# Attention of a decoder pair: outputs copied out of PSUM by ScalarE, the query mask added by TensorE, maxima scores in pairs of row groups

## The edit

Three things change. After step 1 of the next body ScalarE copies denominators and outputs from the two PSUM banks to SBUF; VectorE works from there, and the first product waits for the copies alone. The query mask, split in two parts as the key mask is, is added in PSUM by two more matmuls with the identity for each bank, and VectorE takes all four maxima of a bank by one reduction. The maxima scores of two banks, from two row groups, are issued together at eight of the steps in the place of one or two banks at twelve.

```diff
-            TWO_MAXIMA = (6, 7, 9, 10)
...
+            PAIR_STEPS = (0, 2, 4, 5, 6, 7, 9, 10)
...
-            def sq_tensor(self, pe, b, par, k):
...
+            def sq_tensor(self, pe, b, par, m):
...
+                pe.wait_ge(self.sqread, 16 * b + 2 * m + 2)
+                if m == 0:
+                    pe.wait_ge(self.mask_lo, 2 * b + 2)
+                for k in (2 * m, 2 * m + 1):
+                    own = ps[:, k % 2, :].rearrange("p (j w s) -> p j w s", j=2, w=2)[:, :, 0, :]
+                    for n, part in enumerate((mq_hi, mq_lo)):
+                        pe.matmul(own, ident_r[:], part[:, par, :].unsqueeze(1).to_broadcast([P, 2, TOK]),
+                                  start=(n == 0), stop=False, skip_group_check=True)
                 for j in range(2):
-                    mm = pe.matmul(ps[:, k % 2, 256 * j:256 * j + 256], QT[rows, par, g0 + j, :],
-                                   KAT[rows, par, g0 + j, :, :], start=True, stop=True)
-                mm.then_inc(self.sq, 1)
+                    for k in (2 * m, 2 * m + 1):
+                        r, g0 = self.max_heads(k)
+                        rows = slice(32 * r, 32 * r + 32)
+                        mm = pe.matmul(ps[:, k % 2, 256 * j:256 * j + 256], QT[rows, par, g0 + j, :],
+                                       KAT[rows, par, g0 + j, :, :], start=False, stop=True, skip_group_check=True)
+                        if j == 1:
+                            mm.then_inc(self.sq, 1)
...
             def pv_tensor(self, pe, b, par, k):
...
-                        pe.wait_ge(self.osteps, self.OSTEPS * b)
+                        pe.wait_ge(self.evac, 2 * b)
...
+            def evacuate_scalar(self, act, b):
+
+                act.wait_ge(self.pv, 4 + 16 * (b + 1))
+                if not isinstance(b, int) or b > 0:
+                    act.wait_ge(self.ol, b)
+                act.wait_ge(self.qkl, 2 * b + 6 if not isinstance(b, int) or b < NSEQ - 2 else 2 * NSEQ)
+                act.copy(DEN, ps[:, 4:6, C:2 * C]).then_inc(self.evac, 1)
+                act.copy(O12, ps[:, 4:6, 0:C]).then_inc(self.evac, 1)
...
+                        if k == 1 and out:
+                            self.evacuate_scalar(act, b - 1)
...
             def sq_vector(self, dve, b, par, k):
...
-                dve.tensor_reduce(MX[:, r, part, 1, at:at + 2], bank.rearrange("p (j w s) -> p j w s", j=2, w=2)[:, :, 1, :],
-                                  AX_X, ALU.max)
-                for j in range(2):
-                    ins = dve.tensor_tensor_reduce(bank[:, 256 * j:256 * j + P], bank[:, 256 * j:256 * j + P],
-                                                   mask_q_sb[:, par, :], 1.0, LOWEST, ALU.add, ALU.max,
-                                                   MX[:, r, part, 0, at + j:at + j + 1])
-                ins.then_inc(self.sqread, 1)
+                dve.tensor_reduce(MX[:, r, part, :, at:at + 2].rearrange("p w j -> p j w"),
+                                  ps[:, k % 2, :].rearrange("p (j w s) -> p j w s", j=2, w=2), AX_X, ALU.max
+                                  ).then_inc(self.sqread, 1)
...
             def out_vector(self, dve, b, part):
...
-                if part == 0:
-                    dve.wait_ge(self.pv, 4 + 16 * (b + 1))
-                    for a in range(2):
-                        dve.reciprocal(O12[:, a], ps[:, 4 + a, C:2 * C]).then_inc(self.osteps, 1)
...
+                if part < 2:
+                    dve.wait_ge(self.evac, 2 * b + 1)
+                    dve.reciprocal(DEN[:, part], DEN[:, part]).then_inc(self.osteps, 1)
+                if part == 2:
+                    dve.wait_ge(self.evac, 2 * b + 2)
                     dve.wait_ge(self.osteps, done + 2)
-                    dve.tensor_tensor(o1, ps[:, 4, 0:C], o1, ALU.mult).then_inc(self.osteps, 1)
+                    dve.tensor_tensor(o1, o1, DEN[:, 0], ALU.mult).then_inc(self.osteps, 1)
...
                 def body(b, par, out, maxima, front, stats_ahead):
-                    for k in range(16):
+                    for m in range(8):
                         if maxima:
-                            self.sq_vector(dve, b + 1, 1 - par, k)
-                        if k == 1 and out:
+                            for k in (2 * m, 2 * m + 1):
+                                self.sq_vector(dve, b + 1, 1 - par, k)
+                        if m == 0 and out:
                             self.out_vector(dve, b - 1, 0)
+                        if m == 1 and out:
                             self.out_vector(dve, b - 1, 1)
-                        if k == 2 and out:
                             self.out_vector(dve, b - 1, 2)
```

More of the change, by code:

```diff
@@ L178, in program @@
             O12 = T2[:].rearrange("p a h d -> p a (h d)")
+            DEN = T1[:].rearrange("p a h d -> p a (h d)")
             KAT = sc("ka_t", [P, 2, QUADS, 2, TOK], F32R)
@@ L184, in program @@
             MXT = sc("max_t", [P, TOK], F32R)
-            mask_q_sb = sc("mask_q", [P, 2, TOK])
+            mq_hi = sc("mask_q_hi", [P, 2, TOK], F32R)
+            with ExitStack() as raw:
+                mq_raw = sb_in(raw)("mask_q_raw", [P, 2, TOK])
+            mq_lo = sc("mask_q_lo", [P, 2, TOK], F32R)
             mask_raw = sc("mask_raw", [P, 2, TOK])
@@ L794, in program, with pair_beside @@
             FX, FQK, FV, FA, FQT0, FQT1, FKT0, FAT0, FKT1, FAT1 = range(10)
-            TWO_MAXIMA = (6, 7, 9, 10)
-            def maxima_beside(self, step):
-                first = step + sum(s < step for s in self.TWO_MAXIMA)
-                return [] if step > 11 else list(range(first, first + 1 + (step in self.TWO_MAXIMA)))
+            PAIR_STEPS = (0, 2, 4, 5, 6, 7, 9, 10)
+            def pair_beside(self, step):
+                return [self.PAIR_STEPS.index(step)] if step in self.PAIR_STEPS else []
             def products_beside(self, step):
@@ L825, in __init__ @@
                 self.ol = sem("at_ol")
+                self.evac = sem("at_evacuated")
                 self.setup, self.vdone = sem("at_setup"), sem("at_values")
@@ L887, in masks_sync @@
             def masks_sync(self, sp, b, par):
-                sp.dma_start(mask_q_sb[:, par, :], mask_q[b]).then_inc(self.mask_in[par], 16)
+                sp.dma_start(mq_raw[:, par, :], mask_q[b]).then_inc(self.mask_in[par], 16)
                 sp.dma_start(mask_raw[:, par, :], mask_k[b]).then_inc(self.mask_in[par], 16)
@@ L920, in body @@
                         sp.wait_ge(self.sqread, 2 + 16 * (b + 1))
-                        sp.wait_ge(self.mask_lo, b + 1)
+                        sp.wait_ge(self.mask_lo, 2 * b + 2)
                         self.masks_sync(sp, b + 2, par)
@@ L1011, in turn_tensor @@
                     mm.then_inc(self.mdone, 1)
-            def sq_tensor(self, pe, b, par, k):
-                if k == 0:
+            def sq_tensor(self, pe, b, par, m):
+                if m == 0:
                     for f in (self.FKT0, self.FAT0):
@@ L1019, in sq_tensor @@
                         pe.wait_ge(self.mxt_sb, b)
-                if k == 8:
+                if m == 4:
                     for f in (self.FKT1, self.FAT1):
                         self.used_up(pe, self.half_front(b), f)
-                r, g0 = self.max_heads(k)
-                rows = slice(32 * r, 32 * r + 32)
-                pe.wait_ge(self.sqread, 16 * b + k + 1)
-                for j in range(2):
-                    mm = pe.matmul(ps[:, k % 2, 256 * j:256 * j + 256], QT[rows, par, g0 + j, :],
-                                   KAT[rows, par, g0 + j, :, :], start=True, stop=True)
-                mm.then_inc(self.sq, 1)
+                pe.wait_ge(self.sqread, 16 * b + 2 * m + 2)
+                if m == 0:
+                    pe.wait_ge(self.mask_lo, 2 * b + 2)
[4 more added lines that the diff above has]
+                                  start=(n == 0), stop=False, skip_group_check=True)
+                for j in range(2):
+                    for k in (2 * m, 2 * m + 1):
[5 more added lines that the diff above has]
+                            mm.then_inc(self.sq, 1)
             def max_tensor(self, pe, b):
@@ L1041, in sk_tensor @@
                 if k == 0:
-                    pe.wait_ge(self.mask_lo, b + 1)
+                    pe.wait_ge(self.mask_lo, 2 * b + 1)
                 pe.wait_ge(self.skread, 16 * b + k + 1)
@@ L1093, in tensor @@
                 self.turn_x_tensor(pe, 1)
-                for k in range(16):
-                    self.sq_tensor(pe, FIRST, 0, k)
-                    if k == 3:
+                for m in range(8):
+                    self.sq_tensor(pe, FIRST, 0, m)
+                    if m == 1:
                         self.project_qk_tensor(pe, 1)
-                    if k == 6:
+                    if m == 3:
                         self.project_v_tensor(pe, 1)
-                    if k == 10:
+                    if m == 5:
                         self.project_a_tensor(pe, 1)
@@ L1109, in body @@
```

(87 more changed lines are left out.)

## What the kernel has to compute

```python
def _L1_xattn_ref(hidden_states, attention_mask, adapter, Wq, Wk, Wv, Wo, gate):
    ...                                    # 32 heads of 8 channels, rotary q and k
    scores = jnp.einsum('bhqd,bhkd->bhqk', q, k) * inv_sqrt_d
    scores = scores + attention_mask
    scores = jnp.maximum(scores, jnp.finfo(scores.dtype).min)
    w = jax.nn.softmax(scores.astype(jnp.float32), axis=-1).astype(q.dtype)
    attn_output = jnp.einsum('bhqk,bhkd->bhqd', w, v)
    ...                                    # a_k, a_v: keys and values of the adapter
    a_scores = jnp.einsum('bhqd,bhkd->bhqk', q, a_k) * inv_sqrt_d
    a_scores = jnp.tanh(gate) * jax.nn.softmax(a_scores.astype(jnp.float32), axis=-1).astype(q.dtype)
    attn_output = attn_output + jnp.einsum('bhqk,bhkd->bhqd', a_scores, a_v)
    return attn_output.transpose(0, 2, 1, 3).reshape(bsz, q_len, hid) @ Wo
...
x = x + jnp.tanh(g_xattn[1]) * _L1_xattn_ref(_layernorm(x, axis=-1), mask_Bx1xSxS_fk0, ctx_2048, ...)
```

## Baseline

| what | before |
|---|---|
| median of three runs | 828.37 us |
| profiled execution, its own time and its span | 827.14 us, 825.3 us |
| TensorE busy (mean granted clock) | 745.1 us, 90% (0.881) |
| VectorE busy | 439.5 us, 53% |
| ScalarE busy | 310.1 us, 38% |
| chain that ended last | PE 77%, DVE 18% |
| L1027 scores for the maxima, 256 matmuls | 76.1 us, 391 ns each |
| L1313 mask and maximum on VectorE, 256 instructions | 68.8 us, 310 ns each |
| L1313 reading out each maximum (300 to 620 us), 232 instructions | 32.8 us, 141 ns each |

### One profiled run, no edit

How to read it: one execution, slowest core, us unless ns; L and a number is a source line. 1 busy time by engine, 2 the same in 40 slices (tenths; PEclk the granted TensorE clock), 3 DMA queues, 4 the chain that set the end, 5 groups by cost and what they waited for, 6 DMA issues and landing times.

```text
span 825.3 us, 14021 instructions
## 1 busy us (share of the span) xinstructions
PE 745.1 (90%) x5384; PEld 567.5 (69%) x5384; DVE 439.5 (53%) x1431; ACT 310.1 (38%) x647; POOL 180.7 (22%) x218
## 2 busy tenths in 40 slices
PE   2786799999888779999999999999988699999998
PEld 2232799999888555656565656666645588888887
DVE  6999555555654364364555554444551444554543
ACT  2121344444433333434425252525234144444442
POOL 3454200000210320312212121313101122222222
PEclk9898899999989765978778796959699599999999
DMA  4353100000000002020101111110110000000000
GB/s 165 103 167 100 52 1 1 1 1 2 0 1 13 11 2 66 9 56 12 47 24 41 30 41 30 38 34 14 52 33 23 1 8 8 7 7 3 5 7 14
DMA packets 20834, 25.37 MB, mean 31 GB/s; under 512 B 2720, under 2 KB 16416, under 8 KB 20512
## 3 DMA queue, kind: packets, MB, share of 16 engines
q1 hardware_dynamic: 20768, 24.47, 10.3%
HBM read 19.75 MB, written 1.05 MB: 25 GB/s over the span
## 4 chain that ended last, share of the span: by engine, by line
PE 77%; DVE 18%; DMA 1%; SPq 1%; ACT 1%; issue 1%; POOL 0%; DVEq 0%; ACTq 0%; PEldq 0%
PE ps L83 16%; PE ps L85 14%; PE ps L84 14%; PE ps L1063 10%; PE ps L1027 7%; PE ps L1049 5%; PE ps L1047 4%; PE ps L633 4%; DVE rope_sin_then_out L1335 3%; PE ps L1009 2%; DVE z L360 2%; DVE mixed_t L367 2%; DVE w_lo L225 2%; DVE ps L1313 1%; DVE row_max L1310 1%; DVE xn_f L404 1%
## 5 line engine op out<-in xcount | busy, mean ns | idle before, releaser
L1237 ACT ACTIVATE probs<-ps 128x512 f32<-128x512 f32 x128 | 76.6, 599 | 189.9 <-PE ps L1063 116.4
L83 PE MATMUL ps<-w_hi,xt_hi 128*128 128x352 f32 (+4 forms) x368 | 134.1, 364 | 7.6 <-DVE hidden L603 5.7
L1310 DVE TENSOR_REDUCE row_max<-ps 128x2 f32<-128x256 f32 x128 | 54.0, 422 | 147.5 <-PE ps L1027 146.9
L84 PE MATMUL ps<-w_lo,xt_hi 128*128 128x352 f32 (+4 forms) x368 | 128.2, 348 | 0.0
L85 PE MATMUL ps<-w_hi,xt_lo 128*128 128x352 f32 (+4 forms) x368 | 128.1, 348 | 0.0
L592 ACT ACTIVATE silu_gate<-ps 128x176 f32<-128x176 f32 (+1 forms) x168 | 56.7, 338 | 148.7 <-PE ps L85 148.4
L83 PEld LDWEIGHTS ps<-w_hi,xt_hi 128*128 128x128 f32 x368 | 71.7, 195 | 15.2 <-DVE hidden L603 6.0
L83 PE MATMUL ps<-w_hi,hidden_t_hi 128*128 128x256 f32 (+1 forms) x272 | 81.9, 301 | 0.0
L1027 PE MATMUL ps<-ka_t,q_t 32*128 32x256 f32 x256 | 76.1, 391 | 5.8 <-DVE row_max L1313 5.4
L1027 PEld LDWEIGHTS ps<-ka_t,q_t 32*128 32x128 f32 x256 | 46.3, 230 | 43.9 <-issue 27.5
L84 PE MATMUL ps<-w_lo,hidden_t_hi 128*128 128x256 f32 (+1 forms) x272 | 76.2, 280 | 0.0
(11 more groups left out here) (168 smaller groups left out, 1395.7 us busy)
## 6 DMA issues: line engine op xcount, KB each, us to landing
w_raw<-in_w_ffn SPq DMA_DIRECT2D x32, 404.0 KB, 3.2
q_blocks<-q_t SPq DMA_DIRECT2D x64, 48.0 KB
toeplitz<-in_toep SPq DMA_DIRECT2D x16, 128.0 KB, 3.1
residual<-in_x SPq DMA_DIRECT2D x2, 512.0 KB, 4.5
ctx_t<-in_ctx_t SPq DMA_DIRECT2D x1, 1024.0 KB, 7.1
wa_raw<-in_w_attn SPq DMA_DIRECT2D x1, 1024.0 KB, 4.8
q_blocks<-max_t SPq DMA_DIRECT2D x64, 8.0 KB
out<-residual SPq DMA_DIRECT2D x8, 128.0 KB, 1.7
```

Of the source, the lines that this page charges most:

```text
L83: pe.matmul(out, hi, w_hi, start=first, stop=False)
L84: pe.matmul(out, hi, w_lo, start=False, stop=False)
L1237: act.activation(PR[:, k % 4, :, :].rearrange("p t q -> p (t q)"), ps[:, 2 + k % 2, :], ACT.Exp).then_inc(self.skread, 1)
L1310: dve.tensor_reduce(MX[:, r, part, 1, at:at + 2], bank.rearrange("p (j w s) -> p j w s", j=2, w=2)[:, :, 1, :], AX_X, ALU.max)
```

## A guess before measuring

TensorE was taken as the bound in the steady attention; 13 us of old gaps and 19 us of clock and tail back, against 10 us of matmuls and 8 to 12 us of new gaps, gave about 12 us faster: 815 us, range 778 to 843.

## On the chip

Faster: a run takes 1.4% less time than it did.

| what | before | after |
|---|---|---|
| median | 828.18 us (824.45 to 833.1) | 815.3 us (812.35 to 823.16) |
| ratio, 95% interval | | 0.986 (0.981 to 0.991) |
| profiled execution, time and span | 827.14 us, 825.3 us | 823.16 us, 821.4 us |
| mean granted clock of that execution | 0.881 | 0.909 |
| TensorE busy | 745.1 us | 734.4 us |

The kernel became 1.4% faster (the medians lie 12.9 us apart). Ratios leave out executions more than 1.5% above the fastest of their kernel, so a ratio can differ from the quotient of two medians. The profiled execution is the slowest of the four after the change; the other three took 812.35 to 816.97 us at a mean clock of 0.922 to 0.927. The two profiles therefore show 3.9 us of the 12.9 us between the medians.

A forecast was written before the change was run, and what follows sets the result against it.

The forecast's parts named there:

- The gap moves rather than vanishes: Steady attention: the 1.81 us wait before the first product goes, but the fourth pair at step 5 waits about 2 us.
- The slow stretch gets shorter, since it begins later and ends where it did: Attention bodies: the clock falls some 4 us of work later, giving back 2 to 3 us a sequence, about 16 us.
- Four mask matmuls 0.47 us, the scores 0.4 to 0.6 us a pair, 1 to 2 us more a sequence: TensorE's maxima pairs: 0.1 to 0.2 us more than the old 0.86 us each, 7 to 13 us in all.
- The last sequence loses its gap and gains 3 us: Last attention sequence, which has no maxima: its gap should go, for 3 us gained.
- The price of the slow clock, 8 us a sequence, and 780 us if it stays up: TensorE in attention: about 8 us a sequence lost at the lower clock; near 780 us if the clock stays up.
- strongest other side: Attention: new gap as large, clock down as long, row groups not overlapping, so 842 us; chance of slower 0.23.

## Looking back

### Why the prediction was right, and where its terms were off

The main cause of the outcome is TensorE's clock. The attention takes its eight sequences one after the other, each in a body of 16 steps (bodies 0 to 7). Before the change the clock fell at a gap of 1.81 us in each of bodies 1 to 6 and stood at 0.50 for 17.1 us; with 20.5 us in body 0 that was 123 us, and after the change it was 75 us in the profiled execution. A microsecond of slow clock costs 0.42 us, read from bodies of one program in one execution that take 37.2 us without a fall and 44.4 us with 17.1 us of it (0.28 to 0.45 us in other kernels). So the 48 us less are worth 20 us. Against them stand 6 to 7 us by which the same bodies became longer at full clock: 1.7 us in body 0 (33.1 us against 31.4 us in a kernel with the old instructions whose clock stayed up), by the same price some 0.6 us in each of bodies 1 to 5, and 1.8 us in body 6. Bodies 0 to 6 are in fact 13.3 us shorter. The start is 7.6 us longer, body 7 and the tail 1.8 us shorter; that leaves 7.5 us, which is what the attention is shorter in the two profiled executions.

That gaps bring the clock down in this kernel is shown by one move: with the changed kernel's multiplications on VectorE placed behind the next two maxima, and nothing else altered, the gap of 1.96 us became two of 0.53 and 0.63 us, the clock never fell in bodies 0 to 6, and the kernel took 785.3 us instead of 815.3 us.

**The gap moves rather than vanishes: right.** The forecast was that ScalarE's copies free the banks in time, but that the second reciprocal and the multiplications then hold up the fourth pair at step 5 by about 2 us. Measured: no wait before the first product, and 1.96 to 1.97 us before the fourth pair in each of bodies 1 to 6.

**The slow stretch gets shorter, since it begins later and ends where it did: the direction right, the reason in part only.** The forecast was 2 to 3 us back a sequence, 16 us in all. In the profile bodies 1 to 6 had 10.2, 17.1, 13.7, 17.1, 17.1 and 0 us at 0.50 instead of 17.1 us each. That is 27 us less, worth 11 us. The fall came a step later in each, at step 5 instead of 4. But in three bodies the stretch was as long as before and ended 2 to 3 us later in the body; 7 of the 11 us come from body 6, where the same gap of 1.96 us had no fall behind it. Another 7 us came from body 0, on which the forecast had nothing: 20.5 us of slow clock before and none after. In the three profiled kernels with pairs body 0 had none; in those without it had 20.5, 23.9, 27.3 and 20.5 us, and none in one (the old kernel with only one wait made finer, whose body 0 has the same instructions as before: 31.4 us instead of 40.1 us). So it may belong to the pairs or to chance; this was not tried. The Trainium skill, TensorE: Matmul & The Clock Gate, Part 1, says that the monitor's window runs freely, so that the moment of a change of clock differs from run to run. The traces agree in kind: at the same gap of 1.96 us the clock fell between 0.8 us before the gap's end and 1.4 us behind it, and once not at all.

**Four mask matmuls 0.47 us, the scores 0.4 to 0.6 us a pair, 1 to 2 us more a sequence: the mechanism right, the sum too high.** Against the old 0.86 us these figures give 0 to 0.2 us more a pair, not 0.1 to 0.2 us. Measured were 0.99 to 1.13 us a pair: 0.56 to 0.69 us from the first mask matmul to the scores, and 0.43 us for four score matmuls, what two took before. At full clock TensorE is busy 35.2 us a body with the old instructions and 35.9 us with the new: 0.7 us more, 5 us in seven bodies where the sum had 10. Row groups do overlap: with the mask on TensorE but one bank of maxima scores at a time, the body needs 39.9 us of TensorE, so pairing is worth 4 us and all but pays for the mask. The Trainium skill, TensorEngine Tiling (Array Packing), Key Properties, states that tiles of the array work independently and that a change of tiling mode drains it. The traces agree: four score matmuls from two row groups took the 0.43 us of two, and these two took 0.43 us where two neighbours of the same width over the whole array start 0.12 us apart.

**The start of the attention was left out: the term that was missed.** There the maxima of the first sequence run ahead of everything, and four times a pair waits 1.38 us until VectorE has read both banks of the last one. From the first transpose to the first exponential it took 50.9, 50.5 and 50.8 us in the three kernels with pairs, and 43.3 to 44.5 us in the five without. That the pairs do it is shown by the changed kernel with one bank at a time: 44.2 us, and none of those waits. With these 7 us in the sum the forecast would have been 822 us. What made up for it was body 0, 7 us shorter.

**The last sequence loses its gap and gains 3 us: mis-sized.** Body 7 and the tail went from 33.3 to 31.5 us.

**The price of the slow clock, 8 us a sequence, and 780 us if it stays up: right.** It is 7.2 us a sequence, and the kernel whose clock stayed up took 785.3 us.

That the sum met the median within 0.3 us is therefore luck: the direction, the moved gap and the price of the clock were foreseen, but a start 7.6 us dearer, a body 0 7 us cheaper, matmuls 5 us cheaper and 5 us less from the clock of bodies 1 to 6 happened to cancel.

Of the forecast's strongest other side, 842 us, two parts came true, the new gap as large as the old and, in three bodies, the clock down as long; the third did not, since row groups overlap.

Two simpler accounts of the gain don't hold. Mask and pairs are not needed for a gain: the old kernel with the copies and a better order of VectorE, without either, took 791.7 us beside 823.9 us. Nor do the copies by themselves bring it all: alone, with the division in the changed kernel's order, they gave 822.2 us beside 827.8 us, and two lines that only make a wait finer in the old kernel gave 803.8 us. That mask and pairs without the copies still gained 1.1% was not expected (832 to 842 us was, 820.4 us was measured); there VectorE starts its reciprocals earlier, the gap is 1.36 us in place of 1.81 us, and the clock fell in four of six bodies. That this shorter gap is the cause there was not isolated. And the length of gaps is not the whole rule: without the mask on TensorE a gap of 0.72 us was followed by a fall in four of six bodies, with it gaps of 0.53 and 0.63 us by none. Whether the mask matmuls help to hold the clock stays open.

### What to carry to other kernels

Where TensorE is the bound, look for the first gap in front of each fall of its clock and price the gap with the slow stretch behind it: here 1.8 us of waiting cost 9 us. A gap need not vanish; splitting it into pieces gave more than the whole change, either by moving another engine's long work between two short pieces that TensorE waits for (30 us) or by waiting for each bank by itself (20 us at the median, though one execution of four gained nothing). Judge such a change by several executions: one program's bodies fell and did not fall behind the same gaps. Before work is issued in larger units, look at the places where it isn't hidden: a pair that needs both buffers free cannot alternate with its reader.

### What the runs showed of the hardware

- The clock fell to 0.50 at gaps of 1.81 us in six of six bodies and of 1.96 us in five of six, and behind 1.28 + 0.62 us in four of six bodies of one execution and not in the other two, with the same instructions. In a kernel with one gap of 0.72 us it fell in four of six bodies, in one with 0.53 and 0.63 us in none. What decides this in one instance stays open. The Trainium skill, TensorE: Matmul & The Clock Gate, A second HAM failure mode: psum-queue depth-cycling, tells of short idles between groups of matmuls that make the clock swing; these gaps agree in kind.
- Once at 0.50 in bodies 0 to 6 the clock did not come back for 7 to 27 us though TensorE was busy 3.00 of every 3.00 us in most of that time, and it came back at steps 7 or 8 in each kernel. Why there was not tried.
- VectorE's reciprocal of 128x256 takes 1.72 us from PSUM and 1.74 us from SBUF, 6.7 to 6.8 ns a column, where a multiplication of the same shape takes 0.42 us; two reciprocals fill 3.5 us of each body.
